# One loop over the expert tiles, with the slots turned in the middle of a tile and the row numbers read ahead

## The diff under test

Tiles run in one loop on PE, ACT and DVE. In `up(t)` the turn of the next tile's slots stands between the halves; ACT copies them before it does the silu of tile t. The two residual matmuls stand amid the last round's routing (one before `turn_x`, one after `gate`), eight dummy matmuls fewer at each of the two places. For that the last round's PSUM pieces move: turned tokens to bank 5, logits and ranks to free columns of bank 6, dummies to bank 3. The result of the last tile goes to bank 5 instead of 6, so that its `down` doesn't wait for the result before it. SP reads the row numbers of the five early tiles and the weight rows of tiles 1 to 4 before it waits for `slots_out[0]`, then issues the DMAs alternately; likewise two row numbers ahead of `slots_out[1]`, and the weights of tile 5 before that wait.

```diff
-        y_ps = banks[:, 6, 0:D]
+        y_ps = [banks[:, 6, 0:D]] * (SLOT_TILES - 1) + [banks[:, 5, 0:D]]
+        last_turn = banks[:, 5, SLOTS:SLOTS + SEQ]
+        last_counts = banks[:, 6, SCORE_COLS:]
...
             sp.wait_ge(rows_ready, 1)
-            load_up(0)
+            load_up(0, up_row(0))
+            rows = [slots_row(t) for t in range(EARLY)]
+            up_rows = [up_row(t) for t in range(1, EARLY)]
             sp.wait_ge(slots_out[0], 16 * TOP_K * SEEN // P)
-            load_slots([0])
-            load_up(1)
-            load_slots(range(1, EARLY))
-            for t in range(2, EARLY):
-                load_up(t)
+            load_slots(0, rows[0])
+            for t in range(1, EARLY):
+                load_up(t, up_rows[t - 1])
+                load_slots(t, rows[t])
             sp.wait_ge(rows_ready, 2)
+            load_up(EARLY, up_row(EARLY))
+            rows = [slots_row(t) for t in range(EARLY, EARLY + 2)]
             sp.wait_ge(slots_out[1], 16 * TOP_K * SEQ // P)
-            for t in range(EARLY, SLOT_TILES):
-                load_slots([t])
-                load_up(t)
+            for t, row in enumerate(rows, EARLY):
+                load_slots(t, row)
+            load_up(EARLY + 1, up_row(EARLY + 1))
+            for t in range(EARLY + 2, SLOT_TILES):
+                load_slots(t, slots_row(t))
+                load_up(t, up_row(t))
...
+                up_product(t, 0, g_ps[t % 2]).then_inc(gate_up_done, 1)
+                if t + 1 < SLOT_TILES:
+                    turn_slots(t + 1)
+                up_product(t, 1, u_ps[t % 2]).then_inc(up_done, 1)
...
-            keep_clock(24)
+            add_residual(0)
+            keep_clock(16, banks[:, 3])
             pe.wait_ge(pv_kept, after(2 * BATCH))
             pe.wait_ge(x_norm_ready, BATCH)
-            turn_x(LAST, misc)
-            keep_clock(4)
+            turn_x(LAST, last_turn)
+            keep_clock(4, banks[:, 3])
             pe.wait_ge(x_kept, BATCH)
             gate(LAST)
-            keep_clock(16)
+            add_residual(1)
+            keep_clock(8, banks[:, 3])
             pe.wait_ge(chosen_ready, BATCH)
-            pe.wait_ge(logits_kept, BATCH)
             rank(LAST)
-            keep_clock(8)
+            keep_clock(8, banks[:, 3])
             pe.wait_ge(ranks_kept, LAST)
             turn_slots(0)
             pe.wait_ge(table_ready, 1)
-            for t in range(EARLY):
-                up(t)
...
-            add_residuals()
-            down(EARLY - 1)
-            pe.wait_ge(table_ready, 2)
-            turn_slots(EARLY)
-            for t in range(EARLY, SLOT_TILES + 1):
+            for t in range(SLOT_TILES + 1):
                 if t < SLOT_TILES:
                     up(t)
-                if t + 1 < SLOT_TILES:
-                    turn_slots(t + 1)
-                if t > EARLY:
+                if t == 1:
+                    pe.wait_ge(w_in, 16 * EXPERTS)
+                    pe.wait_ge(ranks_kept, BATCH)
+                if t == EARLY + 1:
+                    pe.wait_ge(table_ready, 2)
+                if t:
                     down(t - 1)
...
             keep_slots(0)
-            for t in range(EARLY):
-                silu_gate(t)
-                if t + 1 < EARLY:
-                    keep_slots(t + 1)
-            keep_slots(EARLY)
-            for t in range(EARLY, SLOT_TILES):
-                silu_gate(t)
+            for t in range(SLOT_TILES):
                 if t + 1 < SLOT_TILES:
                     keep_slots(t + 1)
+                silu_gate(t)
```

More of the change, by code:

```diff
@@ L567, in _, with keep_clock @@
             zeros_b = zeros[:, 0:P].bitcast(BF16)
-            def keep_clock(count):
+            def keep_clock(count, bank=banks[:, 4]):
                 for _ in range(count):
-                    nc.tensor.matmul(banks[:, 4, SCORE_COLS:], zeros_b[:, 0:P], zeros_b[:, P:],
+                    nc.tensor.matmul(bank[:, SCORE_COLS:], zeros_b[:, 0:P], zeros_b[:, P:],
                                      start=True, stop=True, skip_group_check=True)
@@ L684, in turn_slots, with up_product @@
                 nc.tensor.transpose(xs_ps, xs[:, t, 0:D], ident).then_inc(xs_turned, 1)
+            def up_product(t, m, ps):
+                for j in range(FT):
+                    last = nc.tensor.matmul(
+                        ps[:, j * P:(j + 1) * P],
+                        w_up[t % UP_BUFFERS][:, m * FFN + j * P:m * FFN + (j + 1) * P],
+                        xst[t % 2][:], start=True, stop=True, skip_group_check=True)
+                return last
             def up(t):
@@ L691, in up, with add_residual @@
                     pe.wait_ge(mul_done, t - 1)
[L692 to L705 removed]
+                up_product(t, 0, g_ps[t % 2]).then_inc(gate_up_done, 1)
+                if t + 1 < SLOT_TILES:
+                    turn_slots(t + 1)
+                up_product(t, 1, u_ps[t % 2]).then_inc(up_done, 1)
+            def add_residual(i):
+                nc.tensor.matmul(sums_ps[i], ident,
+                                 x_mid[:, 4 * i:4 * i + 4].rearrange("p t d -> p (t d)"),
+                                 start=True, stop=False, skip_group_check=True)
             def add_results(i, t):
@@ L910, in _ @@
             sequence(LAST, True)
-            keep_x(LAST, misc)
+            keep_x(LAST, last_turn)
             copy_x(LAST)
@@ L1454, in _ @@
             later_tiles()
-            for t in range(EARLY):
-                multiply(t)
-                if t:
-                    result(t - 1)
-            result(EARLY - 1)
-            for t in range(EARLY, SLOT_TILES + 1):
+            for t in range(SLOT_TILES + 1):
                 if t < SLOT_TILES:
                     multiply(t)
-                if t > EARLY:
+                if t:
                     result(t - 1)
```

57 lines of the change are left out of this document (22 added, 35 removed).

## What the kernel has to compute

```python
x = x + xattn(layernorm(x), ctx, ctx)
h = layernorm(x)
probs = softmax(h @ gate_w + gate_b)             # 8 experts
top_w, top_idx = top_k(probs, 2); top_w /= top_w.sum(-1)
x = x + sum_k top_w[k] * (silu(h @ w1[e_k]) * (h @ w3[e_k])) @ w2[e_k]
```

## Where the time went without the edit

| | us |
|---|---|
| median of 3 runs | 196.92 (195.86 to 198.69) |
| the profiled execution | 196.57 |
| its span | 194.8 |
| PE busy in it | 177.7 (91%) |
| DVE, ACT, POOL busy | 107.8, 70.2, 59.7 |

### Profiler output for the unedited kernel

The page is one execution under the profiler, slowest core; times in us unless marked ns, Lnnn a source line. Parts: engine busy times, 40 slices in busy tenths (PEclk is TensorE's granted clock), DMA queues, the critical chain, the costliest instruction groups (busy, mean ns, idle before and its releaser), DMA issues.

```text
span 194.8 us, 4807 instructions
## 1 busy us (share of the span) xinstructions
PE 177.7 (91%) x1673; PEld 161.1 (83%) x1673; DVE 107.8 (55%) x382; ACT 70.2 (36%) x127; POOL 59.7 (31%) x85
## 2 busy tenths in 40 slices
PE   7798999998999979999999399899999999999980
PEld 7675988887898858988789288796899999999980
DVE  3888655566577864777567484331333343335534
ACT  2452545356334643345530253131233323322300
POOL 1455001054100675003715425133033323332400
PEclk9999999999999999999999859999999999999997
DMA  5211000599999998000100556899898768810064
GB/s 192 79 30 28 4 0 0 154 169 203 197 186 158 282 284 252 2 3 0 57 30 28 135 152 171 269 277 282 285 286 247 243 227 251 240 62 27 30 198 125
DMA packets 28695, 28.47 MB, mean 146 GB/s; under 512 B 2224, under 2 KB 24368, under 8 KB 28672
## 3 DMA queue, kind: packets, MB, share of 16 engines
q1 hardware_dynamic: 27344, 25.26, 51.6%
q0 software_dynamic: 1184, 2.45, 3.6%
q10 hardware_dynamic: 144, 0.46, 0.6%
HBM read 18.98 MB, written 8.78 MB: 143 GB/s over the span
## 4 chain that ended last, share of the span: by engine, by line
PE 64%; DVE 14%; DMA 9%; issue 5%; SPq 3%; POOL 3%; POOLq 0%; DVEq 0%
PE banks L694 18%; PE banks L727 9%; PE banks L521 6%; PE banks L455 6%; PE banks L525 5%; PE banks L523 5%; PE banks L481 5%; PE banks L448 3%; DVE neg_max L1146 3%; DMA y_all<-results 2%; DMA w_up<-in_up 2%; DMA slots<-xm,place_i 2%; PE banks L532 2%; POOL slots L998 2%; DVE bn L1080 1%
## 5 line engine op out<-in xcount | busy, mean ns | idle before, releaser
L694 PE MATMUL banks<-xst,w_up 128*128 128x128 f32 x368 | 46.2, 280 | 2.7 <-DMA w_up<-in_up 1.0
L694 PEld LDWEIGHTS banks<-xst,w_up 128*128 128x128 f32 x368 | 43.9, 196 | 3.8 <-issue 2.6
L807 ACT ACTIVATE probs<-banks 128x768 f32<-128x768 f32 x32 | 25.7, 811 | 27.5 <-PE banks L488 27.4
L1424 DVE TENSOR_TENSOR hid<-silu,banks 128x512 f32<-128x512 f32 x23 | 15.8, 688 | 33.5 <-PE banks L694 33.5
L1054 POOL DMA_INDIRECT results<-y,xs x21 | 20.7, 985 | 43.0 <-DVE y L1430 43.0
L899 ACT ACTIVATE silu<-banks 128x512 f32<-128x512 f32 x23 | 13.7, 597 | 36.0 <-PE banks L694 36.0
L521 PE MATMUL banks<-v_nat,probs 128*128 128x128 f32 x128 | 26.3, 287 | 0.0
L1144 DVE TENSOR_REDUCE neg_max<-banks 128x2 f32<-128x256 f32 x32 | 13.5, 423 | 21.8 <-PE banks L473 21.7
L727 PE MATMUL banks<-w_down,hid 128*128 x184 | 24.4, 276 | 0.7 <-DVE y L1430 0.7
L525 PE MATMUL banks<-v_nat,probs 128*128 128x128 f32 x128 | 24.8, 275 | 0.0
L523 PE MATMUL banks<-v_nat,probs 128*128 128x128 f32 x128 | 24.7, 275 | 0.0
(11 more groups left out here) (137 smaller groups left out, 243.1 us busy)
## 6 DMA issues: line engine op xcount, KB each, us to landing
w_up<-in_up SPq DMA_DIRECT2D x23, 512.0 KB, 4.6
slots<-pads SPq DMA_DIRECT2D x8, 524.0 KB, 11.5
w_down<-in_L_ffn_w SPq DMA_DIRECT2D x8, 256.0 KB, 5.3
xs<-slots SPq DMA_DIRECT2D x23, 65.5 KB, 3.6
results<-zeros SPq DMA_DIRECT2D x1, 1024.0 KB, 8.7
y_all<-results SPq DMA_DIRECT2D x4, 256.0 KB, 4.1
k_in<-in_ctx SPq DMA_DIRECT2D x4, 128.0 KB, 3.1
token_no<-in_every_token SPq DMA_DIRECT2D x1, 512.0 KB, 6.1
```

Of the source, the lines that this page charges most:

```text
L694: last = nc.tensor.matmul(ps[:, j * P:(j + 1) * P], w_up[t % UP_BUFFERS][:, m * FFN + j * P:m * FFN + (j + 1) * P], xst[t % 2][:], start=T ...
L807: nc.scalar.activation(probs[g % 2][half][:], s2[half][:, :, 0:SCORE_COLS], ACT.Exp)\
L1424: nc.vector.tensor_tensor(hid[t % 2][:], silu[t % 2][:], u_ps[t % 2], ALU.mult)\
```

## On the chip

Faster: a run takes 1.7% less time than it did.

The changed kernel takes 192.8 us at the median of four runs (192.55 to 193.03), the one before 196.81 on the same chip: 4.0 us gained of the 4.6 forecast, 192.8 against 192.0, inside the range. The ratio, 0.983 with the 95% interval [0.980, 0.986], is taken over fast runs alone, is not that of the two medians, and stands for 3.4 us. The profiled execution took 192.87 (196.57 before, so 3.70 less), its span is 191.1 (194.8 before).

The account below looks back on a forecast made before the run. Bound: when tiles can begin, then PE's work and gaps. Tile 0 at 116.33, plus 0.63 half clock and 18.63, puts tile 7 at 135.6 against 140.16; 4.6 off 196.57 gives 192.0 us, range 190.0 to 194.5.

Parts of the forecast that it names:

- The bound: Early tiles on PE: their start plus PE's work and gaps set the time; tile 7's `up` at 135.6, not 140.16.
- Row numbers ahead of the wait: SP before the early tiles: nine readings of 0.57 us, tile 0's slots at 112.2, tile 2's weights at 113.8.
- The residual products: PE amid last routing: the second product at half clock, 1.72 less 0.94 for eight dummies, delays tile 0 by 0.78 us.
- The half clock of tile 0: Tile 0's `up` on PE: from 116.33 to 117.6 at half clock, costing 0.63 us.
- One loop, turn mid-tile: PE tile loop: steady tile stays 2.79 us; the wait for `xst` and two waits of 0.41 go.
- The rival of a bubble in each tile: Turn between the halves of `up`: 0.41 us per turn, 22 turns cost 9.0, giving 201.0 us; chance 0.05.
- What is late next: Slots of tile 5, after the last scatters: land at 127.9, wanted at 128.1, 0.2 us of room.
- Own bank: Last tile's `down` on PE: may start before VectorE takes the previous result; worth nothing.
- The end: From tile 7 to program end: no term of its own; the 4.6 us saved taken whole off the profiled 196.57.
- The rival that the clock stays up: PE ahead of `turn_x`: shorter idle stretch keeps full clock; 6.4 us saved, 190.2 us; chance 0.18.
- The rival of supply: DMA queue: scatters landing at 5.4 us make tile 5's slots 2 us late, 194.0 us; chance 0.18.

Follow-up runs that it names:

- Experiment 2: Changed kernel with SP's old order, one row-number reading ahead of each DMA; 194.88 us.
- experiment 8: Changed kernel with the turn of the next tile's slots behind all of `up` and silu ahead of ACT's copy; 192.69 us.
- experiment 10: Changed kernel with the last tile's result back in the common bank, its `down` waiting as the others do; 192.34 us.
- experiment 9: Changed kernel run once more, unaltered, beside a later group of kernels on one chip; 192.41 us.
- 3: Changed kernel with both residual products back between tiles 4 and 5, and 24 and 16 dummy matmuls as before; 193.63 us.
- experiment 4: Changed kernel with 56 instead of 16 dummy matmuls behind the first residual product, ahead of `turn_x`; 192.08 us.
- experiment 7: Changed kernel with the second residual product moved ahead of `turn_x`, and 16 dummies instead of 8 behind `gate`; 191.58 us.
- 5: Changed kernel with 56 instead of 16 dummies ahead of `turn_x`, and SP issuing early slots ahead of weights, seven readings before its wait; 191.09 us.
- experiment 11: Kernel of 5 with weights of tile 3 issued after the first half of tile 1's `up`, those of 4 and 5 after tile 2's; 190.60 us.
- experiment 1: Kernel before with only SP's new order: nine row numbers read ahead of the wait, loads issued alternately; 195.10 us.
- 12: Kernel of experiment 11 with the second residual product ahead of `turn_x`, 16 dummies ahead, 12 behind replacing 56, 16 behind `gate`; 191.09 us.
- 6: Changed kernel with only SP's load order altered: early slots ahead of weights, seven readings before the wait, 16 dummies kept; 192.54 us.

## Afterwards

### Why the prediction was right, and where not

**The bound.** Right. Tile 7 was to come at 135.6 and came at 135.90, without idle time of PE but for two tenths. The chance of 0.69 that the time falls below 193.0, the prediction's line for a change that can be told from none at 2%, came out on the edge: the median is 192.80, while the ratio with its interval says 1.4 to 2.0% and stays within the 2%. All of the gain lies ahead of it; the steady tile is 2.79 as before.

**Row numbers ahead of the wait.** Right in time and in size: nine readings in a row take 0.56 each ((112.28 - 0.17 - 106.63 - 0.41) / 9), the slots leave at 112.28 (112.2), tile 2's weights at 114.30 (113.8, SP was held up 0.4 once). Experiment 2 shows the price of leaving it out.

**The residual products: mis-sized, 1.42 for 0.78.** The mechanism was right (clock at half, product in place of dummies, all of it arriving at tile 0). Of the 1.42, 1.04 is the exchange itself: from the product to `rank` 2.70 pass (112.45 to 115.15), where the 16 dummies before took 1.66 (112.07 to 113.73). The product took 1.84 from its start to the next one (112.45 to 114.29), 0.12 over the 1.72. Eight dummies less gave back 0.80 (1.66 less 0.86), not 0.94: the working took the *duration* of the row, 1.87 for the 16, but the next instruction starts 1.66 after their start, before that duration is over; start to start is what a stretch costs. 0.25 more are `turn_x` and the dummies behind it, which now run at half clock, as it fell 0.75 earlier (`gate` ran at half clock in both, 0.87 to the next start). The last 0.13 is the whole trace, shifted.

**The half clock of tile 0: 0.63, became nothing.** The sum kept the clock down until 117.6, as before. In this trace it fell earlier and was back at 116.8, before tile 0 began. The two errors, 0.63 too little ahead of tile 0 and 0.63 too much in it, cancelled each other. Where the clock falls differs from trace to trace, and no run shows why: in experiments 8 and 10 it was back at 118.1 and 118.4, and tile 0's `up` lost 0.81 and 0.69 to it. A part of that came back ahead of it (`rank` stood 9.45 us behind residual(0) in the kernel after, 9.20 in experiment 10), and a part at tile 5, whose slots then came in time, so that tile 7 moved by a tenth only (experiment 10 above).

**One loop, turn mid-tile.** Right; experiment 8 shows what the turn is worth, one wait of 0.46 (0.62 with what follows it), and that its place costs a steady tile nothing either way. Joining the loops has no experiment of its own: that the two gaps of 0.41 go with it is read from the trace, where tiles 5 and 6 follow without them. The rival of a bubble in each tile (201.0) is out.

**What is late next: right by two errors.** The prediction had the slots of tile 5 leave at 124.2, land 3.6 us later at 127.9, and be wanted at 128.1: 0.2 of room (its own terms, 124.2 and 3.6, make 127.8 and 0.3). They left at 126.44 and PE turned them at 128.37, 0.18 late. The scatters were issued 0.55 later than worked out (the mis-sized product) and the last took 1.6 longer to land beside the weights (5.6 for 4.0); by then the DMA engines had little left to do (busy share 0.17 from 124 to 126 in experiment 9, the same kernel), and the slots needed only 1.9. That the queue costs the early tiles nothing holds for the kernel after, but only because PE came late. The slots of tile 1 landed at 117.35 (113.75 and 3.6) and were wanted at 117.93, where the working had 1.5 us of room; those of tile 4 landed at 124.17, not near 122.5. In experiments 3, 4 and 7 a PE that came sooner waited for slots.

**Own bank.** Nothing, as experiment 10 shows.

**The end: 0.57 not in the sum.** The prediction carried tile 7's gain to the last instruction unchanged. The last scatter gave 1.25 of it back, and the reading back returned 0.68.

**The rival that the clock stays up (190.2).** The clock did fall. In their traces experiments 4 and 7 keep it up, and they come to 0.979, 0.4 to 0.8 us under the kernel after, not 1.8 (for 4 that is within its interval): the working gave the slots 0.3, and they took 2.58 and 1.02. With the loads' order (5) it is 191.09, with their pace (11) 190.60. The Trainium skill (page "TensorE: Matmul & The Clock Gate", section "Why this matters for your kernels") warns that idle gaps between bursts of matmuls bring the half rate back. The runs bear that out: all nine traces with the idle stretch of 2.82 us or more show the fall, the five with no stretch over 1.05 ahead of `turn_x` show none there.

**The rival of supply (194.0).** It cost 0.2 us here. It is the next bound behind each thing that makes PE earlier.

### What to carry to other kernels

When one engine is made earlier, look at once at what was late only because that engine was: here loads with 0.6 us of room became the bound as soon as TensorE's clock stayed up. Small loads that are needed soon go ahead of large ones in the queue, and large ones are kept out of the flight of a scatter on which the next stage waits (experiment 1: the same scatters took 6.1 us for 3.3). A wait that paces the large ones also holds back what stands behind it on the same queue, so readings and small loads belong ahead of it (experiments 11 and 12 had them behind it; ahead was not tried). Cost a replaced stretch from start to start of its rows, not by the durations of the pieces.

### What the runs showed of the hardware

*A scatter beside a full queue.* Median from issue to landing of the four scatters in the same stretch: 3.3 us before, 5.3 after, and 6.1 in experiment 1, where the weights are issued as early as after and the scatters as early as before, and only SP's order differs from the kernel before.

*The clock.* With an idle stretch of 2.82 us ahead of `turn_x` (before: 3.24) it fell in every trace, but not at one moment: in the kernel after 0.46 us ahead of `turn_x`, in the kernel before 0.45 behind its start, in experiment 1, with the same PE code, 1.95 behind it. It stayed at 2.4 GHz in the traces where there were stretches of 0.65 and 1.05 (experiment 7) or of 0.59 (experiment 4).

*A code load in the last scatter.* From the issue of the last results' scatter to SP's reading back 2.53 to 2.56 us pass in the kernel before and in experiments 1, 3, 4, 5, 7, 8, 11 and 12, but 3.81 in the kernel after, 3.85 in experiment 2, 3.64 in 9, 3.53 in 10 and 3.27 in 6. In these five the DMA queues show one packet of instructions between the two moments, 1.2 to 1.9 us after the issue. Kernel after, 178.56 to 182.37 (busy share in 40 slices of the stretch; the queue of instructions):

```profile
DMA  0000000000000000009910000000200000000000
...
q8 instruction: 1, 0.02, 1.6%
```

Experiment 11, 177.53 to 180.06:

```profile
DMA  0000000000000000000000000000993000000000
```

In both the rows of the scatter move about 1.8 us after the issue, in the kernel after one packet follows 0.9 us behind the others (slice 28 of 40). That the code load holds that packet up fits all rows but was not tried; if it does, some tenths to a microsecond of the end depend on when an engine's next instructions are loaded. The kernel before has such a packet too, but 0.3 us after the issue, and there the scatter took 2.56.
